# One fused two-layer decoder on one core: the rounding of the ternary weights moves from VectorE to ScalarE, and the drain of the first attention is put in another order

## The chip, the core and the metric

The kernel runs on one core of a Trainium2 chip as a single program. Its engines run side by side and meet at semaphores: TensorE (PE; its weight loads are PEld), VectorE (DVE), ScalarE (ACT), GpSimd (POOL) and SyncE (SP), which only issues transfers here. The metric is the device time of the core in microseconds (us), the median of several runs.

## The reference

Input x is 8 batches of 128 rows of 256; ctx has the same shape. The program is a decoder of two layers, each with three blocks, and every block adds its result to x after a layer norm of its input. All data is float32. The change lies at the end of the first block and in the second and third:

```python
x = x + _L0_attn_ref(_layernorm(x, axis=-1), ...)          # 16 heads, rope, causal softmax
x = x + _L0_xattn_ref(_layernorm(x, axis=-1), ctx_2048, ctx_2048)
x = x + _L0_ffn_ref(_layernorm(x, axis=-1), L0_ffn_w1, L0_ffn_w2)
...
def _L0_xattn_ref(Q, K, V):
    dk = Q.shape[1]
    x = jnp.einsum('bdn,bdm->bnm', Q, K) / sqrt(dk)
    score = jax.nn.sigmoid(x)
    out = jnp.einsum('bvn,bnm->bvm', V, score)
    return out
...
def _weight_quant(w):
    scale = 1.0 / jnp.clip(jnp.mean(jnp.abs(w)), EPS)
    return jnp.clip(jnp.round(w * scale), -1.0, 1.0) / scale
```

So the second block is an attention whose scores (256 x 256 per batch, contracted over the 128 rows) go through a sigmoid, with no softmax. The third is a feed-forward from 256 to 1024 and back, with a gelu between. Both of its weight matrices are rounded to -1, 0 or 1 after a division by their mean magnitude, and its activations are rounded to 8 bits row by row. The blocks of layer 1 (a slot attention, a masked attention, a gated feed-forward) come after them and are not touched.

## The kernel before, in words

**Tiles.** x stays in SBUF as 128 rows by 8 batches by 256. A "half" is four batches, HB = 4. A norm of a half is `vector_stats` on VectorE (L106 to L111: four statistics, four aggregates, one add of epsilon), one power on GpSimd (L117), and `vector_apply` on VectorE (L123, one instruction for each batch). PSUM has eight banks of 128 x 512, named in pairs as `bank_pair0` to `bank_pair3`.

**First attention** (`semantic_attention`). It is a software pipeline written by hand: every engine runs its own `step(p, c, proj, attn, tail, more)` for head pair p (0 to 7) and half c (0 or 1). One step projects q, k and v for (p, c), does softmax attention of the step before, and multiplies the step before that with the output weights. Pairs 1 to 6 run in a hardware loop; steps (7, 0), (7, 1) and (8, 0) are written out. **Step (8, 0) is the drain**: it has no projection. TensorE does there the scores of the last heads (L762), turns ctx with 16 transposes into banks 0 to 3 (L825), turns the probabilities of the two heads (`turn`, L769, into PT, bank 6) and mixes them with v (`mix`, L779, into OO, bank 7). It also multiplies two halves of the output for the step before (`project_out(0)` and `(1)`, L800, into banks 4 and 5; 12 matmuls of the program each). ScalarE does the exponentials (L533), copies the turned probabilities (L540), copies ctx (L586) and copies each mixed head twice (`copy_mixed`, L552 and L554; the second copy is the high part of a split in two). GpSimd divides by the row sums (L460). VectorE makes the low part (`output_low`, L664) and adds the output to x (`residual`, L669).

**Second block** (`cross_and_ternary`). TensorE computes `score(b)` (L1024) into bank 0 or 1, and ScalarE puts it through the sigmoid (`gate(b)`, L902). TensorE multiplies with the turned ctx (`mix(b)`, L1036) into bank 6 or 7, two batches to a bank, and VectorE adds a bank to x (`residual(j)`, L954). The last two output halves of the first attention, `last_output(0)` and `(1)` (L800 again, results added at L669), stand between the scores: score 0, score 1, last_output 0, score 2, last_output 1, score 3, and then the mixes. They wait for `output_low` of both heads.

**Ternary weights.** `ternary(dve, i, k)` (L305 to L313) rounds matrix i in three passes over 128 x 2048 on VectorE: scale and add the constant MAGIC, subtract MAGIC and take the minimum with 1, take the maximum with -1 into `w_ternary`. Matrix 0 has its passes at the ends of steps (7, 0), (7, 1) and (8, 0). Matrix 1 has all three in VectorE's part of the second block, around the norm of the second half and ahead of `residual(0)`. `add_up_weights` (L569) has summed their magnitudes on ScalarE long before.

**Third block.** After the norm of a half VectorE finds each row's largest magnitude and scale (L960 to L965), ScalarE rounds the rows (`round_rows`, L909), TensorE turns them (L1045), ScalarE copies them out (L913), TensorE multiplies with the first matrix (`go_up`, L1057), and ScalarE applies the gelu (L921). The hidden rows go the same way (L970 to L977 on VectorE, L1066, L930, and `go_down`, L1077).

Order on every engine is the order in which this code is written: there is no scheduler.

## Time and profile before

| | |
|---|---|
| median of 3 runs | 898.41 us (897.57 to 899.76) |
| the profiled execution: its own time | 900.42 us |
| its span in the trace | 898.6 us |
| PE busy | 822.8 us, 92% |
| DVE busy | 701.8 us, 78% |
| ACT busy | 579.7 us, 65% |
| POOL busy | 504.2 us, 56% |
| mean granted clock of TensorE | 0.979 of full speed |

The profiled execution took 900.42 us by the same clock as the runs, 1.8 us more than its span and 2.0 us more than the median. Busy shares are averages over six blocks with different limits, so they do not tell what bounds the stretch that is changed. That stretch lies between about 256 and 330 us from the span's start, and has to be read in order of time. In the timelines, "x8" after a matmul counts instructions as the hardware records them: a float32 matmul of the program is two of them.

### The profile page before, as it was taken

The page shows a single profiled execution, that of the slowest core. Times are in us where ns is not written, and L with a number is a line of the kernel's source. Part 1 is how long each engine was busy: PE and PEld are TensorE (multiplying, and loading weights), DVE is VectorE, ACT ScalarE, POOL GpSimd, SP SyncE. Part 2 cuts the span into 40 slices and gives each one's busy share as a digit, 9 for nine tenths or more (in the row PEclk, how much of TensorE's full clock was granted, in tenths as well). Part 3 has the DMA queues.
Part 4 walks back from the last instruction along what each step waited for, and adds up shares of the span by engine and source line. Part 5 has one row for each costly group of instructions (what it writes and reads, how often), then busy time and mean ns, then how long its engine had stood idle before and what let it go on. Part 6 is the DMA issues. An engine that isn't in the chain of part 4 may idle for free. (4 is left out here: it accounts for less than half of the span.)

```text
span 898.6 us, 17031 instructions
## 1 busy us (share of the span) xinstructions
PE 822.8 (92%) x5691; PEld 696.4 (77%) x5694; DVE 701.8 (78%) x1140; ACT 579.7 (65%) x1400; POOL 504.2 (56%) x441
## 2 busy tenths in 40 slices
PE   5799999999999867789999999999999998788798
PEld 4688888888888746677888888888888887666587
DVE  6767867867877788688888888888988885799633
ACT  5566566566566465557776777677777774776432
POOL 4576576576585100347666667676777765485000
PEclk9899999999999989899999999999999998899999
DMA  9210110110100000101001010101010000300001
GB/s 299 89 48 1 47 47 0 47 47 0 47 13 1 1 1 1 58 1 39 22 0 58 0 58 0 58 0 58 0 58 0 13 1 1 104 1 2 1 1 47
DMA packets 9272, 28.56 MB, mean 32 GB/s; under 512 B 1520, under 2 KB 6192, under 8 KB 7056
## 3 DMA queue, kind: packets, MB, share of 16 engines
q1 hardware_dynamic: 9232, 28.04, 8.9%
q8 instruction: 24, 0.39, 0.2%
q14 instruction: 16, 0.13, 0.0%
HBM read 26.98 MB, written 1.05 MB: 31 GB/s over the span
## 5 line engine op out<-in xcount | busy, mean ns | idle before, releaser
L156 PE MATMUL bank_pair<-xT_hi,a_w_hi 128*128 128x512 f32 x256 | 111.5, 435 | 1.5 <-DVE xT_lo L147 1.5
L156 PE MATMUL bank_pair<-xT_lo,a_w_hi 128*128 128x512 f32 x256 | 102.7, 401 | 0.0
L156 PE MATMUL bank_pair<-xT_hi,a_w_lo 128*128 128x512 f32 x256 | 102.6, 401 | 0.0
L156 PE MATMUL bank_pair<-a_w_hi,xT_hi 128*128 128x256 f32 (+1 forms) x256 | 92.2, 360 | 5.6 <-POOL a_w_lo L1209 3.6
L1228 POOL TENSOR_TENSOR a_swapped<-a_swapped,rope 128x512 f32<-128x512 f32 x64 | 88.4, 1401 | 10.3 <-ACT a_swapped L1302 10.3
L456 POOL TENSOR_TENSOR a_swapped<-a_swapped,rope 128x512 f32<-128x512 f32 x32 | 49.9, 1560 | 67.3 <-ACT a_swapped L564 67.3
L156 PE MATMUL bank_pair<-a_w_hi,xT_lo 128*128 128x256 f32 (+1 forms) x256 | 86.2, 337 | 0.0
L156 PE MATMUL bank_pair<-a_w_lo,xT_hi 128*128 128x256 f32 (+1 forms) x256 | 86.1, 336 | 0.0
L117 POOL TENSOR_TENSOR ln_rstd<-ln_var_eps,ln_power 128x4 f32<-128x4 f32 x12 | 13.6, 1132 | 94.7 <-DVE ln_var_eps L111 94.6
L563 ACT ACTIVATE a_swapped<-bank_pair 32x512 f32<-32x512 f32 x32 | 18.9, 591 | 67.5 <-PE bank_pair L156 61.1
L533 ACT ACTIVATE og<-bank_pair,a_nmax 128x128 f32<-128x128 f32 x128 | 45.1, 378 | 24.2 <-DVE a_nmax L624 24.2
L156 PEld LDWEIGHTS bank_pair<-xT_hi,a_w_hi 128*128 128x128 f32 x256 | 49.5, 193 | 12.5 <-DVE a_qT L1423 4.4
L156 PEld LDWEIGHTS bank_pair<-xT_hi,a_w_lo 128*128 128x128 f32 x256 | 49.1, 192 | 12.0
L156 PEld LDWEIGHTS bank_pair<-a_w_hi,xT_hi 128*128 128x128 f32 x256 | 48.3, 189 | 11.6 <-issue 4.5
L1466 DVE RECIPROCAL a_enz<-bank_pair 128x256 f32<-128x256 f32 x32 | 53.9, 1726 | 3.5 <-PE bank_pair L1632 3.5
L1240 POOL TENSOR_TENSOR slot_rms<-slot_mean_eps,ln_power 128x8 f32<-128x8 f32 x15 | 24.6, 1637 | 54.0 <-DVE slot_mean_eps L1507 54.0
L156 PEld LDWEIGHTS bank_pair<-xT_lo,a_w_hi 128*128 128x128 f32 x256 | 49.6, 194 | 6.3
L1308 ACT ACTIVATE a_v<-bank_pair 128x256 f32<-128x256 f32 x64 | 24.7, 387 | 45.2 <-PE bank_pair L156 36.5
L624 DVE TENSOR_REDUCE a_nmax<-bank_pair 128x4 f32<-128x512 f32 x32 | 22.0, 691 | 39.3 <-PE bank_pair L762 39.1
L156 PEld LDWEIGHTS bank_pair<-a_w_hi,xT_lo 128*128 128x128 f32 x256 | 48.0, 188 | 5.7
L156 PEld LDWEIGHTS bank_pair<-a_w_lo,xT_hi 128*128 128x128 f32 x256 | 48.3, 189 | 3.7
L648 DVE SCALAR_TENSOR_TENSOR a_swapped<-bank_pair,a_pair_scale,rope 32x512 f32<-32x512 f32 x64 | 48.2, 754 | 0.9
(283 smaller groups left out, 2657.9 us busy)
## 6 DMA issues: line engine op xcount, KB each, us to landing
slot_w_raw<-in_w SPq DMA_DIRECT2D x8, 1280.0 KB, 5.4
a_w_raw<-in_w SPq DMA_DIRECT2D x7, 1024.0 KB, 4.7
x_ffn_w<-in_ffn_w SPq DMA_DIRECT2D x2, 1024.0 KB, 9.4
x<-in_x SPq DMA_DIRECT2D x2, 512.0 KB, 5.5
a_w_raw<-in_w SPq DMA_DIRECT2D x2, 512.0 KB, 7.2
ctx<-in_ctx SPq DMA_DIRECT2D x1, 1024.0 KB, 16.5
out<-x SPq DMA_DIRECT2D x4, 256.0 KB, 2.6
f_gate_f<-in_ffn_gate SPq DMA_DIRECT2D x1, 704.0 KB, 4.3
```

The source lines that it names most:

```text
L117: pool.tensor_tensor(self.rstd[:, mine], self.var_eps[:, mine], self.power[:, mine], ALU.pow).then_inc(self.rstd_ready, 1)
L156: last = pe.matmul(out, w, x, start=(kts[0] == 0 and i == 0), stop=(kts[-1] == KT - 1 and i == len(passes) - 1))
L456: pool.tensor_tensor(sw, sw, rope0[:, 2:3, :].to_broadcast([128, HB, S]), ALU.mult).then_inc(sine_done, 1)
L533: last = act.activation(probs[e][:, b, :], SC[e][:, b * 128:(b + 1) * 128], ACT.Exp, bias=nmax[e][:, b:b + 1], accum_out=rsum[e][:, b:b + 1])
L563: act.activation(sw[64:96, :], bank[96:128, :], ACT.Copy)
L624: dve.tensor_reduce(nmax[e][:, :], SC[e][:, :].rearrange("p (b t) -> p b t", b=HB), AX.X, ALU.max, negate=True).then_inc(maxed, 1)
L648: last = dve.scalar_tensor_tensor(out=sw[o0:o1], in0=src[i0:i1], scalar=pair_scale[i0:i1, e:e + 1], in1=rope0[i0:i1, 1:2, :].to_broadcast( ...
L1228: pool.tensor_tensor(sw, sw, rope1[:, 1:2, :].to_broadcast([128, HB, S]), ALU.mult).then_inc(sine_done, 1)
L1240: pool.tensor_tensor(rms[:, :, :], mean_eps[:, :, :], norm.power[:, :].rearrange("p (e b) -> p e b", e=2), ALU.pow).then_inc(rms_done, 1)
L1308: act.activation(v[c][:, b, :], PROJ[(4 + b) % 3][:, 0:256], ACT.Copy)
L1466: dve.reciprocal(enz[c][:, part].rearrange("p b e m -> p (b e m)"), AUX[:, i * 256:(i + 1) * 256]).then_inc(enz_ready, 1)
```

## The change

1. **Ternary weights.** `ternary_round` (ScalarE, scale and add MAGIC, in place), `ternary_clip` (VectorE, both bounds in one pass around MAGIC, in place) and `ternary_back` (ScalarE, subtract MAGIC into `w_ternary`) take the place of the three passes on VectorE. Both roundings stand in step (7, 0) of ScalarE, the two clips at the ends of steps (7, 0) and (7, 1) of VectorE, `ternary_back(0)` in step (7, 1), and `ternary_back(1)` behind the eight gates.
2. **Drain.** `project_out(0)` stands ahead of `turn(0)`; the second head is mixed into bank 6 and no longer waits for the copy of the first; the copies of ctx are spread on ScalarE; `output_low(1)` stands ahead of `vector_apply`.
3. **Second block.** Both `last_output` stand ahead of all scores; four score banks in place of two; `residual(0)` ahead of `vector_apply(1, 1)`.
4. **Gelu table.** A gelu of 16 columns that nobody reads stands behind `ternary_back(1)`.

```diff
@@ -295,22 +295,29 @@
...
         mean_done = sem("x0_mean")
-        rounding = sem("x0_rounding")
+        w_rounded = sem("x0_w_rounded")
+        w_clipped = sem("x0_w_clipped")
+        w_back = sem("x0_w_back")
...
-        def ternary(dve, i, k):
...
-            dve.wait_ge(rounding, 3 * i + k) if i or k else dve.wait_ge(mean_done, 2)
-            if k == 0:
-                dve.tensor_scalar(w_round[:, :], w_f[:, i, :], recip[:, i:i + 1], MAGIC, ALU.mult, ALU.add).then_inc(rounding, 1)
-            elif k == 1:
-                dve.tensor_scalar(w_round[:, :], w_round[:, :], MAGIC, 1.0, ALU.subtract, ALU.min).then_inc(rounding, 1)
-            else:
-                dve.tensor_scalar(w_ternary[:, i, :], w_round[:, :], -1.0, None, ALU.max).then_inc(rounding, 1)
+        def ternary_round(act, i):
...
+            act.wait_ge(mean_done, 2)
+            act.activation(w_f[:, i, :], w_f[:, i, :], ACT.Copy, scale=recip[:, i:i + 1], bias=MAGIC).then_inc(w_rounded, 1)
...
+        def ternary_clip(dve, i):
...
+            dve.wait_ge(w_rounded, i + 1)
+            dve.tensor_scalar(w_f[:, i, :], w_f[:, i, :], MAGIC + 1.0, MAGIC - 1.0, ALU.min, ALU.max).then_inc(w_clipped, 1)
...
+        def ternary_back(act, i):
...
+            act.wait_ge(w_clipped, i + 1)
+            act.activation(w_ternary[:, i, :], w_f[:, i, :], ACT.Copy, bias=-MAGIC).then_inc(w_back, 1)
@@ -343,6 +350,7 @@
...
             proj_bank = lambda c, k: PROJ[(6 * c + k) % 4]
+            mix_bank = lambda proj, e: OO if proj or e == 0 else PT
@@ -372,7 +380,8 @@
...
-            pool_part, act_part, dve_part, pe_part = cross_and_ternary(st, {"qk": qk[0], "w_raw": w_raw, "qk_odd": qk_odd, "v": v[0], "swapped": swapped})
+            pool_part, act_part, dve_part, pe_part = cross_and_ternary(st, {"qk": qk[0], "w_raw": w_raw, "qk_odd": qk_odd, "v": v[0], "swapped": swapped,
+                                                                      "q_scale": q_scale, "logit": logit})
@@ -549,7 +558,7 @@
...
                             hold(act, out_lo, p, 2, c - 2, e)
-                            act.activation(oT[e][:, :], OO[:, :], ACT.Copy).then_inc(mix_evac, 1)
+                            act.activation(oT[e][:, :], mix_bank(proj, e)[:, :], ACT.Copy).then_inc(mix_evac, 1)
@@ -578,13 +587,22 @@
...
                             split_high(p, V)
+                        def copy_ctx(j):
+                            act.wait_ge(ctx_turned, j + 1)
+                            act.activation(ctxT[:, :, j * 256:(j + 1) * 256],
+                                           banks[j][:, :].rearrange("p (k n) -> p k n", k=KT), ACT.Copy).then_inc(ctx_evac, 1)
+                        if attn and not proj:
+                            copy_ctx(0)
...
                         if attn and not proj:
-                            for j in range(B // 2):
-                                act.wait_ge(ctx_turned, j + 1)
-                                act.activation(ctxT[:, :, j * 256:(j + 1) * 256],
-                                               banks[j][:, :].rearrange("p (k n) -> p k n", k=KT), ACT.Copy).then_inc(ctx_evac, 1)
+                            copy_ctx(1)
+                            copy_ctx(2)
+                        if isinstance(p, int) and (p, c) == (PAIRS - 1, 0):
+                            ternary_round(act, 0)
+                            ternary_round(act, 1)
+                        if isinstance(p, int) and (p, c) == (PAIRS - 1, 1):
+                            ternary_back(act, 0)
@@ -600,6 +618,8 @@
...
                             copy_mixed(1)
+                        if attn and not proj:
+                            copy_ctx(3)
@@ -699,15 +719,14 @@
...
                         if isinstance(p, int) and p == PAIRS - 1:
-                            ternary(dve, 0, c)
+                            ternary_clip(dve, c)
...
                             output_low(0)
+                            output_low(1)
                             norm.vector_apply(dve, 1, 0)
-                            output_low(1)
-                            ternary(dve, 0, 2)
@@ -772,11 +791,12 @@
...
                             hold(pe, v_evac, p, 2, c - 1, 1)
-                            hold(pe, mix_evac, p, 2, c - 1, e - 1)
+                            if proj or e == 0:
+                                hold(pe, mix_evac, p, 2, c - 1, e - 1)
...
                             for b in range(HB):
-                                last = pe.matmul(OO[:, b * S:(b + 1) * S], v[h][:, b, e * 128:(e + 1) * 128],
+                                last = pe.matmul(mix_bank(proj, e)[:, b * S:(b + 1) * S], v[h][:, b, e * 128:(e + 1) * 128],
@@ -825,9 +845,10 @@
...
                                 t.then_inc(ctx_turned, 1)
+                            project_out(0)
...
                             turn(0)
-                        if tail and only in (None, 0):
+                        if tail and only in (None, 0) and not (attn and not proj):
@@ -856,7 +877,7 @@
...
             gates = [spare["qk"][i // 2][i % 2][:, :].rearrange("p (k n) -> p k n", k=2) for i in range(4)]
-            SC, OO = banks[0:2], banks[6:8]
+            SC, OO = banks[0:4], banks[6:8]
@@ -899,7 +920,7 @@
...
                         act.wait_ge(mixed, (b - HB) // 2 + 1)
-                    act.activation(gates[b % HB][:, :, :], SC[b % 2][:, :].rearrange("p (k n) -> p k n", k=2),
+                    act.activation(gates[b % HB][:, :, :], SC[b % HB][:, :].rearrange("p (k n) -> p k n", k=2),
@@ -932,6 +953,8 @@
...
                     gate(b)
+                ternary_back(act, 1)
+                act.activation(spare["q_scale"][:, :], spare["logit"][:, :], ACT.Gelu_apprx_tanh)
@@ -983,11 +1006,8 @@
...
                 norm.vector_stats(dve, 1, 1)
-                ternary(dve, 1, 0)
+                residual(0)
                 norm.vector_apply(dve, 1, 1)
-                ternary(dve, 1, 1)
-                ternary(dve, 1, 2)
-                residual(0)
@@ -1016,12 +1036,12 @@
...
                     pe.wait_ge(norm.xn_ready, B + b + 1)
-                    if b >= 2:
-                        pe.wait_ge(gated, b - 1)
+                    if b >= HB:
+                        pe.wait_ge(gated, b - HB + 1)
...
                     for n in range(KT):
-                        last = pe.matmul(SC[b % 2][:, n * 256:(n + 1) * 256], norm.xn[:, b, n * 128:(n + 1) * 128],
+                        last = pe.matmul(SC[b % HB][:, n * 256:(n + 1) * 256], norm.xn[:, b, n * 128:(n + 1) * 128],
@@ -1048,7 +1068,7 @@
...
                     if t == 0:
-                        pe.wait_ge(rounding, 3)
+                        pe.wait_ge(w_back, 1)
@@ -1069,17 +1089,17 @@
...
                     if t == 0:
-                        pe.wait_ge(rounding, 6)
+                        pe.wait_ge(w_back, 2)
...
                     last.then_inc(down, 1)
+                for j in range(2):
+                    last_output(j)
...
                     score(b)
-                    if b in (1, 2):
-                        last_output(b - 1)
```

**TensorE, from the turned ctx to the mixes of the second block.** `og0` and `og1` are the probabilities of the two heads, `ogT_hi`/`ogT_lo` the split mixed heads. Before:

```order
L825 MATMUL bank_pair1<-ident,ctx 128x128 x8
L769 MATMUL bank_pair3<-ident,og0 128x128 x4
L800 MATMUL bank_pair2<-a0_w_hi,ogT_hi0 128x256 x2
...
L779 MATMUL bank_pair3<-a0_probsT1,gate_odd 128x128 x4
L1024 MATMUL bank_pair0<-ctx,x_norm 128x256 x4
L800 MATMUL bank_pair2<-a0_w_hi,ogT_hi0 128x256 x2
...
L1024 MATMUL bank_pair0<-ctx,x_norm 128x256 x2
L1036 MATMUL bank_pair3<-a0_qT0,ctxT 128x256 x2
```

With the change:

```order
L845 MATMUL bank_pair1<-ident,ctx 128x128 x8
L820 MATMUL bank_pair2<-a0_w_hi,ogT_hi0 128x256 x2
...
L788 MATMUL bank_pair3<-ident,og0 128x128 x4
...
L799 MATMUL bank_pair3<-a0_probsT1,gate_odd 128x128 x4
L820 MATMUL bank_pair2<-a0_w_hi,ogT_hi0 128x256 x2
...
L1044 MATMUL bank_pair0<-ctx,x_norm 128x256 x4
L1044 MATMUL bank_pair1<-ctx,x_norm 128x256 x4
L1056 MATMUL bank_pair3<-a0_qT0,ctxT 128x256 x2
```

The first output half stands ahead of the turned head, and both late output halves (24 matmuls) ahead of four scores that now stand together.

**VectorE, from the first norm of the second block to its first residuals.** Before:

```order
L664 TENSOR_TENSOR ogT_lo0<-ogT0,ogT_hi0 128x512
L123 TENSOR_SCALAR x_norm<-x,ln_mean_var,ln_rstd 128x256 x4
L664 TENSOR_TENSOR ogT_lo1<-ogT1,ogT_hi1 128x512
L313 TENSOR_SCALAR w_ternary<-x0_ffn0_w_round 128x2048
L669 TENSOR_TENSOR x<-x,bank_pair2 128x512 x2
...
L309 TENSOR_SCALAR x0_ffn0_w_round<-x0_ffn0_w,x0_ffn0_w_recip 128x2048
L123 TENSOR_SCALAR x_norm<-x,ln_mean_var,ln_rstd 128x256 x4
L311 TENSOR_SCALAR x0_ffn0_w_round<-x0_ffn0_w_round 128x2048
L313 TENSOR_SCALAR w_ternary<-x0_ffn0_w_round 128x2048
L954 TENSOR_TENSOR x<-x,bank_pair3 128x512 x2
```

With the change:

```order
L684 TENSOR_TENSOR ogT_lo0<-ogT0,ogT_hi0 128x512
L684 TENSOR_TENSOR ogT_lo1<-ogT1,ogT_hi1 128x512
L123 TENSOR_SCALAR x_norm<-x,ln_mean_var,ln_rstd 128x256 x4
L689 TENSOR_TENSOR x<-x,bank_pair2 128x512 x2
...
L977 TENSOR_TENSOR x<-x,bank_pair3 128x512
L123 TENSOR_SCALAR x_norm<-x,ln_mean_var,ln_rstd 128x256 x4
L977 TENSOR_TENSOR x<-x,bank_pair3 128x512
```

Four passes over 128 x 2048 are gone from here, and the first residual stands ahead of the norm.

**ScalarE in step (7, 0) and behind the gates.** With the change:

```order
L549 ACTIVATE a0_probsT0<-bank_pair3 128x512
L310 ACTIVATE x0_ffn0_w<-x0_ffn0_w,x0_ffn0_w_recip 128x2048 x2
L572 ACTIVATE a0_swapped1<-bank_pair1 32x512
...
L923 ACTIVATE a0_kT1<-bank_pair1 128x512
L320 ACTIVATE w_ternary<-x0_ffn0_w 128x2048
L957 ACT_TABLE_LOAD
L957 ACTIVATE a0_q_scale<-a0_logit 128x16
L930 ACTIVATE a0_w_raw<-x_norm,f0_inv 128x256 x4
```

Three large instructions and a small one are added at these two places (the fourth large one stands in step (7, 1)); the table load stood ahead of the first gelu and now stands ahead of the rounding of the rows.

## Rows read from the trace of the kernel before

**Rows 1.** The page's busy time by engine.

```profile
PE 822.8 (92%) x5691; PEld 696.4 (77%) x5694; DVE 701.8 (78%) x1140; ACT 579.7 (65%) x1400; POOL 504.2 (56%) x441
```

**Rows 2.** Timeline of TensorE (start us, duration us, idle before and its releaser).

```profile
285.09 1.91 PE L825 MATMUL bank_pair<-ident,ctx 128*128 128x128 f32 x16
288.57 0.65 PE L769 MATMUL bank_pair<-ident,og 128*128 128x128 f32 x4 [1.56 <-POOL og L460]
288.98 0.48 PE L800 MATMUL bank_pair<-a_w_hi,ogT_hi 128*128 128x256 f32 x2
...
291.94 0.60 PE L769 MATMUL bank_pair<-ident,og 128*128 128x128 f32 x4
292.37 1.06 PE L779 MATMUL bank_pair<-a_probsT,gate_odd 128*128 128x128 f32 x8
294.21 1.13 PE L779 MATMUL bank_pair<-a_probsT,gate_odd 128*128 128x128 f32 x8 [0.78 <-ACT ogT L552]
296.98 3.44 PE L1024 MATMUL bank_pair<-ctx,x_norm 128*128 128x256 f32 x8 [1.64 <-DVE x_norm L123]
...
305.06 1.03 PE L1036 MATMUL bank_pair<-a_qT,ctxT 128*128 128x256 f32 x4
...
309.57 3.88 PE L1024 MATMUL bank_pair<-ctx,x_norm 128*128 128x256 f32 x16 [0.90 <-DVE x_norm L123]
```

**Rows 3.** Short windows: busy time of each engine, then TensorE's granted clock, DMA.

```profile
288.00:290.00 2.00, 1.43 (x12) 1.44 (x13) 0.18 (x1) 1.32 (x6) 1.64 (x3) 1.00 0.00 0
...
298.00:300.00 2.00, 2.00 (x7) 1.57 (x5) 1.64 (x2) 0.76 (x2) 0.00 (x0) 0.50 0.00 0
300.00:302.00 2.00, 2.00 (x14) 1.91 (x14) 0.00 (x0) 0.60 (x1) 0.00 (x0) 0.80 0.03 8
```

**Rows 4.** Timeline of VectorE, drain and second block.

```profile
287.21 0.18 DVE L630 RECIPROCAL a_rinv<-a_rsum 128x4 f32<-128x4 f32 x1 [0.98 <-ACT og L533]
...
290.69 0.69 DVE L669 TENSOR_TENSOR x<-x,bank_pair 128x512 f32<-128x512 f32 x1 [1.91 <-PE bank_pair L800]
...
292.86 1.40 DVE L106 BATCH_NORM_STATS2 ln_stats<-x 128x6 f32<-128x256 f32 x4
...
294.76 0.69 DVE L664 TENSOR_TENSOR ogT_lo<-ogT,ogT_hi 128x512 fp32r<-128x512 f32 x1
...
304.39 0.69 DVE L669 TENSOR_TENSOR x<-x,bank_pair 128x512 f32<-128x512 f32 x1 [1.60 <-PE bank_pair L800]
...
306.92 1.28 DVE L309 TENSOR_SCALAR x_ffn_w_round<-x_ffn_w,x_ffn_w_recip 128x2048 f32<-128x2048 f32 x1
309.10 1.38 DVE L123 TENSOR_SCALAR x_norm<-x,ln_mean_var,ln_rstd 128x256 f32<-128x256 f32 x4 [0.91 <-POOL ln_rstd L117]
310.40 1.22 DVE L311 TENSOR_SCALAR x_ffn_w_round<-x_ffn_w_round 128x2048 f32<-128x2048 f32 x1
```

**Rows 5.** Timeline of VectorE, from the first residual of the second block.

```profile
312.80 1.28 DVE L954 TENSOR_TENSOR x<-x,bank_pair 128x512 f32<-128x512 f32 x2
314.11 1.41 DVE L106 BATCH_NORM_STATS2 ln_stats<-x 128x6 f32<-128x256 f32 x4
```

**Rows 6.** Timeline of ScalarE, the first row from 18 us, the others from step (7, 0) on.

```profile
18.77 1.92 ACT L569 ACTIVATE x_ffn_w_round<-x_ffn_w 128x2048 f32<-128x2048 f32 x1 [0.33 <-DMA x_ffn_w<-in_ffn_w]
...
257.02 0.60 ACT L540 ACTIVATE a_probsT<-bank_pair 128x512 f32<-128x512 f32 x1
261.48 0.59 ACT L563 ACTIVATE a_swapped<-bank_pair 32x512 f32<-32x512 f32 x1 [3.86 <-PE bank_pair L156]
...
293.46 0.60 ACT L552 ACTIVATE ogT<-bank_pair 128x512 f32<-128x512 f32 x1 [0.29 <-PE bank_pair L779]
...
296.65 1.28 ACT L606 ACT_TABLE_LOAD   x1
...
320.33 1.71 ACT L909 ACTIVATE a_w_raw<-x_norm,f_inv 128x256 f32<-128x256 f32 x4 [6.24 <-DVE f_back L965]
...
327.73 1.71 ACT L909 ACTIVATE a_w_raw<-x_norm,f_inv 128x256 f32<-128x256 f32 x4
```

## The prediction

> **What bounds the kernel now.** The busy shares come first: TensorE works 92% of the span, no other engine over 78% [rows 1]. A share is a mean over the blocks, so I read next the timeline of TensorE where the change lies. Before the drain it has no gap. In the drain and the second block it waits 1.56 us for GpSimd's division, 0.78 us for ScalarE's copy of the first mixed head, and 1.64 us for VectorE's norm [rows 2]. The short windows show a second loss there. The granted clock is 1.00 up to 290 us, and after those three gaps it is 0.50 (1.2 GHz) from 298 to 300 and 0.80 on the mean of the next two microseconds [rows 3]. The eight records of scores 0 and 1 take 3.44 us, while the sixteen of scores 4 to 7 take 3.88 us at full clock [rows 2].
>
> The timeline of VectorE shows what ends last. It adds the last half of the first attention at 304.39 and has its statistics of that half done at 306.92. Then it passes over the ternary weights, normalises at 309.10 after a wait for GpSimd, passes twice more, and adds the first residual of the second block only at 312.80 [rows 4, 5]. That residual's two mixes started at 305.06 [rows 2] and need 1.72 us (below). So the result lay in PSUM from about 307.0 and VectorE was the late one by 5.8 us. From 314.11 on everything hangs on VectorE: ScalarE is idle for 6.24 us before it can round the rows at 320.33 [rows 5, 6]. **The place to forecast is therefore one instant: the start of the statistics for the third block, 314.11 us before** [rows 5]. What follows is one chain with the same instructions, and it should move as a block.
>
> **The change, part by part.** The unit prices at full clock, all from these rows. An output half is 12 matmuls in the 1.5 us from 288.98 to where the second begins (both end at 291.94, so 2.96 for two). A turned head is 0.43 (291.94 to 292.37). Four scores are 3.5 (sixteen records in 3.88 us less the 0.4 drain of the last), so 0.86 each. A mix of the second block has the same matmuls in number and shape, so 0.86 too. From the start of an output half to VectorE's addition of it pass 1.71 us (288.98 to 290.69) [rows 2, 4].
>
> *First rounding, step (7, 0).* ScalarE gets two passes over 128 x 2048. The nearest row is the Abs pass of the same size, 1.92 us, so 3.84 us for two [rows 6]. They start when `copy_turned(0)` ends at 257.62, and ScalarE has 3.86 us until it is wanted at 261.48 [rows 6]. I cost them at 0; TensorE's long projections hide them. The cover is thin: a pass with a scale pointer that takes 0.1 us more makes ScalarE 0.2 us late, and behind it wait the swap, GpSimd's sine, VectorE's addition and the next scores. Bounds 0 and +0.5 us. The page "ScalarE: Activation LUTs" of the Trainium skill (What ACT_TABLE_LOAD costs) adds about 93 ns for each pointer operand and lets neighbours overlap by as much; by that the two would take 3.88 us, and the sum would stay the same.
>
> *Clips and `ternary_back(0)`.* VectorE's passes at the ends of steps (7, 0) and (7, 1) are replaced one for one: 0. `ternary_back(0)` falls into the same wait of ScalarE one step later, which now holds one pass in place of two: 0.
>
> *Drain.* `project_out(0)` needs only the exponentials of the first head, done by 287.21 [rows 4], and TensorE's turned ctx, issued by 287.0. It starts about 287.2 and ends at 288.7, just when the division that `turn(0)` waited for is done (288.57). So 1.4 us of the 1.56 us gap are filled. `turn(0)`, `project_out(1)` and `turn(1)` follow without a gap, and the first mix starts at 290.98, not 292.37. The second mix needs only its turned head copied: it starts at about 291.95, not 294.21, so 2.3 us earlier. ScalarE copies the first mixed head 1.09 us after its mix starts [rows 2, 6], at 292.07; at 0.6 us each its four copies end at about 294.5. VectorE's statistics end 1.90 us after their start (292.86 to 294.76); their start moves by 1.4 to 291.5, their end to 293.4. Then `output_low(0)` lies at 293.4 to 294.1 and `output_low(1)` at 294.5 to 295.2 (0.69 each) [rows 4].
>
> *Last outputs ahead.* `last_output(0)` starts at 294.2. Its low part of the second head comes last and finds 295.2 in time. Both halves end at 297.15, and the second is added at 297.4 to 298.0. Before, that addition started at 304.39 [rows 4]. The four scores follow: 297.15 to 300.6. The sigmoid's table load, 1.28 us [rows 6], ends at about 296.3 and is hidden. The two mixes end at 302.3, and 0.2 us later the result is there: **302.5 in place of about 307.0, 4.5 us earlier.** Of these 4.5 us some 2.9 are gaps that are filled (five gaps before, one of about 1.3 us left) and 1.6 the stretch at half clock.
>
> *Passes out of the second block.* Between 307.0 and 314.11 VectorE spent 7.1 us. Now, at 302.5, it has long finished its statistics (298.0 + 1.9), GpSimd its power, and it has nothing else to do. It adds (0.6), normalises four batches (1.38), adds the second bank (0.7; its mixes end at 304.0, so it is there) and starts the statistics at 305.3. That is 2.8 us in place of 7.1: **4.3 us.** The three passes that left are 1.28 + 1.22 + 1.2 = 3.7 us; the rest is the order and a shorter wait for GpSimd. TensorE wants the first normalised batch at 304.0 and gets it at 303.6.
>
> *Behind the gates.* ScalarE ends its eighth gate near 308.4. One pass (1.92), the table load (1.28) and the small gelu (0.2) take it to 311.8. The rows can be rounded at 305.3 + (320.33 - 314.11) = 311.5. So ScalarE may be 0.3 us late here, but the next rounding waits for VectorE at 319.0 and finds ScalarE free, as the table load is no longer before the gelu: 0. The same page says that a switch to another table set costs 1.38 us of drain on top of the load; by that ScalarE would start at 313.2. Before, the load ended and its first activation started without such a gap, so I keep 0, and the bound is +1.4 us.
>
> **Sum.** 4.5 + 4.3 = 8.8 us; start of the statistics 305.3 in place of 314.11. I take 8.7 for small lateness on ScalarE. The profiled execution of 900.42 us would become 891.7. The median of the runs is 2.0 us lower, 898.41, so the forecast for it is **889.7 us**.
>
> **Rivals.**
> - *TensorE falls to half clock in the new order too.* For: it did so after gaps of 1.56, 0.78 and 1.64 us [rows 2, 3]. Against: one gap of 1.56 us alone did not bring it down (1.00 in 288 to 290), and only one of about 1.3 us is left ahead of the last outputs. If it falls for as long as before, 3.5 us of full-rate work takes 1.75 us more, now all on the path: 891.4 us. The page "TensorE: Matmul & The Clock Gate" (HAM oscillation) says that bursts parted by waits are each begun at the slow rate, which is this case; the row at 288 to 290 speaks against it for a single short gap. 20%.
> - *ScalarE is the late one.* The two roundings overrun (0.5), or the table switch brings the 1.4 us into the chain of the rows: 890.2 to 891.6. For: 0.02 us of slack in step (7, 0). Against: the later rounding has over 5 us of room. 10%.
> - *The gain is smaller because VectorE's passes were only cover.* If the mixes end later than I place them (each microsecond of TensorE there now costs one), only the 3.7 us of the passes stay: 894.7 us. Against: before, the passes ended 5.8 us after the mixes. 4%.
> - *Slower.* The last outputs now stand ahead of all scores, so everything from 294.2 to 310.9 hangs on TensorE without cover: 16.7 us of full-rate work. If the clock stays at 0.50 for all of it, it costs 16.7 us more and takes back the 8.7: 906.4. The change turns into a loss once more than 8.7 us of that work runs at half rate. Before, the slow stretch here was no longer than some 4 us [rows 3]. 2%.
> - *The change does nothing that counts*: within 2.7 us of before. It needs 6 us or more of half-rate work, or a new wait of that size. 3%.
>
> **How the numbers follow.** My forecast, full clock and ScalarE in time, has 61%. 0.3% (2.7 us) is about what a measurement of this kernel can tell from no change. All cases but the last two are faster than that: 0.95 faster, 0.03 same, 0.02 slower. The range begins at 888.0, as gaps may fill better than I place them (the remaining 1.3 us) and a median moves by some 0.5 us. It ends at 892.6, which takes in the half-clock case with 0.5 us of lateness on ScalarE and leaves out the last three rivals.
>
> **What would show it.** Right: statistics of the third block near 305.3; `project_out(0)` at 287.2; the last output added near 297.4; a granted clock of 1.00 from 294 to 304; ScalarE's two rounding passes over before 261.5 and no gap of TensorE behind them; the distance from those statistics to the end of the program as before, 584.5 us (898.6 - 314.11). Wrong: a window at 0.50 between 294 and 302; a wait of TensorE for scores in step (7, 1); ScalarE busy when the second rows are ready; or a distance to the end that has changed, which would mean that a later block did not just move.

## The result

The changed kernel takes **893.73 us** (median of 8 runs, 888.77 to 895.23); the kernel before, beside it, 898.56 us (8 runs, 897.57 to 900.12). The ratio is 0.9935, with a 95% interval of 0.9920 to 0.9951. So it is faster by 4.8 us. The forecast was 889.7 us in a range of 888.0 to 892.6: the direction is right, the time lies 1.1 us outside.

The profiled execution took 893.98 us, with a span of 892.2 us. TensorE's timeline of the changed kernel, same columns as [rows 2]; the profile's lines are about 20 higher than before (L820 is `project_out` and `last_output`, L788 a turned head, L799 the mixes of the first block, L1044 and L1056 scores and mixes of the second):

```profile
289.58 2.01 PE L799 MATMUL bank_pair<-a_probsT,gate_odd 128*128 128x128 f32 x16
292.71 0.51 PE L820 MATMUL bank_pair<-a_w_hi,ogT_hi 128*128 128x256 f32 x2 [1.12 <-DVE ogT_lo L684]
...
295.69 3.61 PE L1044 MATMUL bank_pair<-ctx,x_norm 128*128 128x256 f32 x16
299.14 1.03 PE L1056 MATMUL bank_pair<-a_qT,ctxT 128*128 128x256 f32 x4
```

One gap of 1.12 us is left of the three in [rows 2], the two mixes follow each other, and sixteen records of scores take 3.61 us. The short windows of the same stretch, as in [rows 3], show a granted clock of 1.00:

```profile
288.00:290.00 2.00, 2.00 (x19) 2.00 (x19) 0.81 (x2) 1.70 (x4) 0.87 (x3) 1.00 0.00 0
...
298.00:300.00 2.00, 2.00 (x11) 1.75 (x10) 0.47 (x6) 1.41 (x3) 1.01 (x1) 1.00 0.00 0
300.00:302.00 2.00, 2.00 (x11) 1.76 (x10) 0.93 (x2) 0.00 (x0) 0.00 (x0) 1.00 0.00 0
```

VectorE's timeline, which answers to [rows 4, 5]:

```profile
291.97 0.69 DVE L684 TENSOR_TENSOR ogT_lo<-ogT,ogT_hi 128x512 fp32r<-128x512 f32 x1
293.12 0.69 DVE L684 TENSOR_TENSOR ogT_lo<-ogT,ogT_hi 128x512 fp32r<-128x512 f32 x1 [0.46 <-ACT ogT_hi L563]
...
295.18 1.40 DVE L689 TENSOR_TENSOR x<-x,bank_pair 128x512 f32<-128x512 f32 x2
...
301.07 0.69 DVE L977 TENSOR_TENSOR x<-x,bank_pair 128x512 f32<-128x512 f32 x1 [2.57 <-PE bank_pair L1056]
301.68 1.38 DVE L123 TENSOR_SCALAR x_norm<-x,ln_mean_var,ln_rstd 128x256 f32<-128x256 f32 x4
...
303.68 1.41 DVE L106 BATCH_NORM_STATS2 ln_stats<-x 128x6 f32<-128x256 f32 x4
```

VectorE now waits 2.57 us for TensorE's mixes; before it was the late one. The third block's statistics begin at 303.68, not 314.11. Of these 10.43 us, 1.56 were there before the drain: the last row maximum of step (8, 0) stands at 283.40 in place of 284.96, and 1.45 of that at the first row maximum already (29.73, 31.18), where the start-up differs from execution to execution. So the change gave **8.9 us in this pair of executions; the forecast said 8.8**.

But the end came only 6.4 us earlier (span 892.2 to 898.6). About 4 us of the lead went in blocks that the change does not touch: 2.6 of them in the causal block (the masked attention of layer 1), the other 1.4 between 304 and 757 us, not traced further. In the causal block, from one block's statistics to the next, the two losses, with the clock in windows at the same places:

```profile
775.60 1.39 DVE L106 BATCH_NORM_STATS2 ln_stats<-x 128x6 f32<-128x256 f32 x4
...
813.15 1.07 DVE L106 BATCH_NORM_STATS2 ln_stats<-x 128x6 f32<-128x256 f32 x3
...
839.11 1.08 DVE L106 BATCH_NORM_STATS2 ln_stats<-x 128x6 f32<-128x256 f32 x3
```

```profile
787.00:791.00 4.00, 3.80 (x31) 2.88 (x32) 3.93 (x5) 2.77 (x7) 1.57 (x3) 0.57 0.00 0
831.00:835.00 4.00, 4.00 (x22) 3.17 (x14) 0.68 (x2) 2.35 (x4) 0.00 (x0) 0.57 0.02 4
```

Two stretches at TensorE's lower level (1.2 GHz) lie there, and the distances are 37.55 and 25.96 us. Both are longer than in the profile before (36.59 and 24.37 us), which has no such stretch there. Was that the price of the change, or the luck of an execution? The experiments ask this first.

ScalarE's timeline, which answers to [rows 6] (L310 the roundings, L572 the swap, L320 `ternary_back`, L957 the gelu's table, L930 the rounding of rows):

```profile
255.96 3.89 ACT L310 ACTIVATE x_ffn_w<-x_ffn_w,x_ffn_w_recip 128x2048 f32<-128x2048 f32 x2
259.92 0.59 ACT L572 ACTIVATE a_swapped<-bank_pair 32x512 f32<-32x512 f32 x1
...
306.75 1.90 ACT L320 ACTIVATE w_ternary<-x_ffn_w 128x2048 bf16<-128x2048 f32 x1
308.66 1.28 ACT L957 ACT_TABLE_LOAD   x1
309.96 0.22 ACT L957 ACTIVATE a_q_scale<-a_logit 128x16 f32<-128x16 f32 x1
310.08 1.69 ACT L930 ACTIVATE a_w_raw<-x_norm,f_inv 128x256 f32<-128x256 f32 x4
...
317.30 1.71 ACT L930 ACTIVATE a_w_raw<-x_norm,f_inv 128x256 f32<-128x256 f32 x4 [1.35 <-DVE f_back L988]
```

### The profile page after: what moved, and what is told of

It reads as the page before. It is cut to its first block and busy times, and to the rows that moved or that the text cites. A ratio compares the mean times of both kernels' runs of the same rounds, so it can differ in the third digit from the quotient of the medians.

```text
span 892.2 us, 17035 instructions
## 1 busy us (share of the span) xinstructions
PE 823.3 (92%) x5694; PEld 697.1 (78%) x5694; DVE 696.6 (78%) x1136; ACT 587.5 (66%) x1405; POOL 503.8 (56%) x441
## 5 line engine op out<-in xcount | busy, mean ns | idle before, releaser
L572 ACT ACTIVATE a_swapped<-bank_pair 32x512 f32<-32x512 f32 x32 | 18.9, 591 | 60.7 <-PE bank_pair L156 55.0
```

The lines of the kernel that those rows point to most:

```text
L572: act.activation(sw[64:96, :], bank[96:128, :], ACT.Copy)
```

## The experiments

All were timed in five rounds, in four batches on three chips, with the kernel before beside them: 898.64 us is the median of its 89 runs in all (895.6 to 903.5). Its medians by batch were 900.06, 898.61, 898.45 and 898.09 us; the ratios are against those. "The measure" below is the distance from the last row maximum of step (8, 0) to the third block's statistics. It leaves out the start-up and all blocks from the third on: 29.15 us in the profile of before, 20.28 us after.

### Both kernels again

> The kernel before once more, unchanged. Theory LATER CLOCK (the change saves its 8.8 us up to the statistics of the third block, and later blocks that it does not touch lose some of it at TensorE's half clock): runs within 1.5 us of 898.5, and a trace whose half-clock windows lie where they lay before (20 to 36, 296 to 302, 320 to 332, 366 to 384, 752 to 776). Theory CHANCE (the spread of 888.8 to 895.2 belongs to every kernel): some runs of it now lie 3 us or more away from 898.5.

> The changed kernel once more, unchanged. LATER CLOCK: again a spread of some 6 us with the fastest near 889, and a trace that starts the statistics of the third block 8.8 us earlier than before counted from step (7, 1), while what it loses behind that goes with windows at half clock after 330 us. CHANCE: a median of 889.7 within 1 us and a spread under 3 us.

Measured: 898.81 us (895.6 to 901.22, 12 runs) and 891.21 us (889.53 to 892.2, 6 runs; ratio 0.9898, 0.9880 to 0.9915). Neither theory was met in full: the changed kernel's runs spread over 2.7 us, not 6, at 891.2, not 889.7, and of the 30 runs of the kernel before only one (903.5) lay 3 us or more from 898.5. The traces tell more. The kernel before, unchanged, in its second profile, TensorE in the drain:

```profile
288.87 0.66 PE L769 MATMUL bank_pair<-ident,og 128*128 128x128 f32 x4 [1.56 <-POOL og L460]
...
294.50 1.13 PE L779 MATMUL bank_pair<-a_probsT,gate_odd 128*128 128x128 f32 x8 [0.78 <-ACT ogT L552]
297.28 1.99 PE L1024 MATMUL bank_pair<-ctx,x_norm 128*128 128x256 f32 x8 [1.65 <-DVE x_norm L123]
...
303.69 1.03 PE L1036 MATMUL bank_pair<-a_qT,ctxT 128*128 128x256 f32 x4
```

The gaps are those of [rows 2] to 0.01 us, and yet the eight records of scores take 1.99 us, not 3.44. **The same three gaps are followed by the lower clock in one execution and not in the next.** The measure is 27.47 us here, 1.68 less than in the first profile. So the local gain without a stretch is 27.47 - 20.28 = 7.2 us, and the rest of the 8.9 was one execution's stretch.

In the changed kernel's second profile the two stretches of the causal block are not there (same windows; then VectorE's statistics):

```profile
787.00:791.00 4.00, 3.68 (x50) 2.95 (x51) 3.95 (x5) 2.77 (x6) 2.63 (x4) 1.00 0.00 0
831.00:835.00 4.00, 4.00 (x35) 2.94 (x34) 0.00 (x0) 2.27 (x5) 0.00 (x0) 1.00 0.01 4
```

```profile
775.43 1.40 DVE L106 BATCH_NORM_STATS2 ln_stats<-x 128x6 f32<-128x256 f32 x4
...
812.00 1.40 DVE L106 BATCH_NORM_STATS2 ln_stats<-x 128x6 f32<-128x256 f32 x4
...
836.36 1.41 DVE L106 BATCH_NORM_STATS2 ln_stats<-x 128x6 f32<-128x256 f32 x4
```

36.57 and 24.36 us: the lengths of before. So the loss of 2.6 us does not come with every execution of the change. Where a stretch falls matters too: `before_again` has one at 831 us (0.57 in 831 to 835), 12 us behind the second of its statistics, and that part still took 24.38 us; in the first profile of the changed kernel the stretch lay 18 us behind them and cost 1.6.

### Each half of the change alone

`ternary_only` has the new rounding, clip and back passes and the gelu's table, and the old order; `order_only` has the rest.

```diff
 ternary_only, against the kernel before
-                            ternary(dve, 0, c)
+                            ternary_clip(dve, c)
...
-                            ternary(dve, 0, 2)
...
-                ternary(dve, 1, 0)
-                ternary(dve, 1, 1)
-                ternary(dve, 1, 2)
```

```diff
 order_only, against the changed kernel
-                            ternary_round(act, 0)
-                            ternary_round(act, 1)
...
-                            ternary_clip(dve, c)
+                            ternary(dve, 0, c)
...
-                ternary_back(act, 1)
```

> Only the ternary weights move to ScalarE (with the gelu table load); drain, score banks and last outputs stay. By my sum VectorE starts the statistics of the third block when its norm is done and two residuals are added: 305.12 + 1.9 + 1.0 (GpSimd without a rival) + 1.4 + 1.3 = 310.8 in place of 314.11, 3.3 us earlier: 895.2. LATER CLOCK: that local gain, and any distance to it lies in half-clock windows behind 330 us. Theory PART (one part of the change harms later work, such as the tables or the weights written by ScalarE): if it is this part, the later loss of 3 to 4 us is here too and the time is 898 or more.

> Only the order, the banks and the last outputs change; the ternary weights stay on VectorE, with one pass ahead of the first residual (under its wait for the mixes) and two ahead of the second (2.45 us that are not covered): 8.8 - 2.45 = 6.4 us earlier, 892.1. LATER CLOCK: that local gain, with a loss behind it in half-clock windows that need not equal that of the full change. PART: if the order is the harmful part, 895.5 or more, with the same place of loss as in the changed kernel.

Measured: 896.53 us (ratio 0.9960, 0.9946 to 0.9975) and 894.59 us (0.9938, 0.9920 to 0.9956). VectorE's last row maximum and the statistics, first of `ternary_only`, then of `order_only`:

```profile
283.51 1.28 DVE L637 TENSOR_REDUCE a_nmax<-bank_pair 128x4 f32<-128x512 f32 x2
...
309.31 1.40 DVE L106 BATCH_NORM_STATS2 ln_stats<-x 128x6 f32<-128x256 f32 x4
```

```profile
284.87 1.27 DVE L632 TENSOR_REDUCE a_nmax<-bank_pair 128x4 f32<-128x512 f32 x2
...
307.54 1.41 DVE L106 BATCH_NORM_STATS2 ln_stats<-x 128x6 f32<-128x256 f32 x4
```

25.80 us for the passes alone, with the half-clock stretch (0.57 in 295 to 299 us), so to be read against 29.15: 3.35 us. 22.67 us for the order alone, which has no such stretch. Against 29.15 that is 6.5 us, against 27.47 4.8 us. Like with like, 3.35 and 4.8 us add up to 8.2 where both together give 7.2, so about 1 us is saved by either half alone and only once. The expected 3.3 us for the passes came out. For the order, 6.4 us had been counted with the stretch in it; without it the gain is 4.8, and the total was 2.5 us over the expected 892.1. Theory PART falls: from the third block's statistics to the end the two halves took 584.2 and 584.9 us, as before (584.5).

### The changed kernel twice more

> The changed kernel once more, nothing edited. Theory A (the change itself takes 7.2 us away for sure, 8.9 us where an execution of the kernel before has TensorE's half clock in the drain, and the rest of the time varies from execution to execution with the number and place of half-clock stretches in the untouched blocks): from the last row maximum of step (8,0) to the third block's statistics 20.3 us as in both executions so far; the total anywhere between 888.8 and 895.2, the span of the runs so far, its median 890 to 894. Theory B (the changed kernel has a fixed loss of some 4 us in later blocks): the causal block is again 1.0 us longer in one place and 1.6 us in another, and the median is 893.7.

> The changed kernel once more, nothing edited, beside the three kernels below. Theory A (the local gain is fixed, the rest varies with the half-clock stretches): 20.3 us from the last row maximum of step (8,0) to the third block's statistics, the total in 888.8 to 895.2, its median 890 to 894.

Measured: 891.28 us (6 runs, 889.41 to 893.4; ratio 0.9926, 0.9903 to 0.9949) and 892.01 us (6 runs, 889.8 to 895.71; 0.9934, 0.9910 to 0.9958). The measure is 20.28 and 20.29 us: the same in four profiles to 0.01 us. In `after_third` the causal block is as long as in `after_again`; in `after_fourth` only one of its two parts is longer (25.91 us). Theory B, a fixed loss, falls. From the third block's statistics to the end, the four profiles of the changed kernel took 588.5, 585.4, 585.2 and 582.5 us and the two of before 584.5 and 584.0, so one execution lost 4 us there and another gained 2. **All 26 runs of the changed kernel have a median of 891.7 us, against 898.6 for the 89 of before: 7.0 us, by a measure that gives 7.2.** Every run lists its mean granted clock: the changed kernel's two at 0.984 took 888.77 and 889.09 us, one at 0.987 889.80, and its five at 0.975 to 0.977 took 893.47 to 895.71. Four of those five are among the eight runs of the first comparison, whose median is 2 us higher. Whether that was chance or something of that batch or chip is not shown.

### The last outputs back between the scores

```diff
-                for j in range(2):
-                    last_output(j)
                 for b in range(HB):
                     score(b)
+                    if b in (1, 2):
+                        last_output(b - 1)
```

> The changed kernel with the two projections of the last output put back between the cross attention's scores. Theory A (outputs ahead of the scores are worth the wait of the second half's normalisation for them): scores(0), scores(1) come ahead of the first projection again, so that the last residual additions come 1.3 us of matmul later for the first and about 2 us later for the second; the third block's statistics 1.5 to 2.0 us later, 21.8 to 22.3 us behind the last row maximum instead of 20.3, and the total 1.5 to 2 us over the changed kernel's beside it. Rival (four score banks alone did it, the outputs' place is free): 20.3 us and no difference.

Measured: 894.63 us (12 runs), 3.35 us over `after_third` beside it; the measure is 24.04 us. TensorE's scores and a short window behind their start:

```profile
294.43 3.15 PE L1044 MATMUL bank_pair<-ctx,x_norm 128*128 128x256 f32 x8 [2.73 <-DVE x_norm L123]
```

```profile
296.00:298.00 2.00, 2.00 (x7) 1.65 (x6) 0.00 (x0) 0.89 (x2) 0.00 (x0) 0.50 0.03 8
```

Without the outputs in it, the wait for the norm is one gap of 2.73 us, and in this execution the half clock followed. From the first score to the first mix this order takes 8.03 us, where the two profiles of before, with the same order, took 8.08 with the stretch and 6.41 without. So the stretch cost 1.6 us here, and some 2.1 of the 3.76 are the order's, against 1.5 to 2.0 expected. The total missed its 1.5 to 2 us, and the rival (no difference) falls. That the new place of the outputs also keeps the clock up is likely but rests on one profile of this run.

### A third pass in step (7, 0)

```diff
+                            act.wait_ge(mean_done, 2)
+                            act.activation(w_round[:, :], w_f[:, 0, :], ACT.Copy, scale=recip[:, 0:1], bias=MAGIC)
                             ternary_round(act, 0)
                             ternary_round(act, 1)
```

> The changed kernel with one more ScalarE pass over the 128x2048 weights (1.9 us, its result unused) ahead of the two rounding passes in step (7,0). Theory A (two passes fill ScalarE's wait in this step to the last tenth of a microsecond, so that a third one delays everything behind it): the last row maximum in step (8,0) comes 1.5 to 1.9 us later, and the total is 1.5 to 2 us over the changed kernel's. Rival (TensorE does not wait for these copies, ScalarE has room behind the wait as well): under 0.5 us.

Measured: 893.87 us (12 runs), 2.6 us over `after_third`. ScalarE of this kernel, then VectorE's row maximum ahead of the step and the next one:

```profile
256.51 2.00 ACT L603 ACTIVATE x_ffn_w_round<-x_ffn_w,x_ffn_w_recip 128x2048 f32<-128x2048 f32 x1
258.41 3.89 ACT L310 ACTIVATE x_ffn_w<-x_ffn_w,x_ffn_w_recip 128x2048 f32<-128x2048 f32 x2
262.32 0.59 ACT L572 ACTIVATE a_swapped<-bank_pair 32x512 f32<-32x512 f32 x1
```

```profile
250.49 1.53 DVE L646 TENSOR_REDUCE a_nmax<-bank_pair 128x4 f32<-128x512 f32 x2 [2.49 <-PE bank_pair L783]
...
268.76 0.69 DVE L646 TENSOR_REDUCE a_nmax<-bank_pair 128x4 f32<-128x512 f32 x1 [0.94 <-PE bank_pair L783]
```

From the row maximum ahead of the step to the next one are 18.27 us here, 16.44 in the changed kernel and 16.45 before. So two passes are free, and the third, 1.90 us, costs 1.83, all but the 0.07 us that were left. The cover was as thin as the prediction said, and it held. The total rose by more than the 1.5 to 2 us expected; its 12 runs spread over 7 us.

### Matmuls in TensorE's waits

If the lost time is the clock's, it should come back when TensorE's long waits are filled. `fed` is the changed kernel with matmuls whose result nobody reads, in seven waits, of which two are shown:

```diff
+        def fill(pe, bank, n):
+            for _ in range(n):
+                pe.matmul(bank[:, 0:256], ident_h[:, :], mask_h[:, :, :].rearrange("p i n -> p (i n)"), start=True, stop=True)
...
+                fill(pe, banks[4], 10)
                 turn_rows(0)
                 turn_rows(1)
                 go_up(0)
                 go_up(1)
+                fill(pe, banks[4], 30)
                 turn_rows(2)
```

> The changed kernel with matmuls whose result nobody reads (bf16, 256 columns, about 0.11 us each at full clock) put into seven of TensorE's waits: 22 before the first scores, 10 and 30 before the rows of the ternary feed-forward are turned, 18 before its seventh turn, 17 before the first turn of the slots, 16 before the slot block's last turn, 32 before the causal block. None is longer than the wait it stands in at full clock. Theory A (TensorE's clock falls to half behind such waits, and each stretch costs some 1 to 1.7 us of the later chain): the stretches at 29, 319, 340, 357, 746 and 760 us are fewer, the mean granted clock is 0.985 or more instead of 0.976 to 0.984, and the total is 3 to 8 us under the changed kernel's beside it. Rival 1 (the fall of the clock does not hang on these waits): the same clock and the same time, or up to 1 us more. Rival 2 (where the clock is at half already, the added matmuls take twice as long and run over the wait): slower by 1 to 5 us.

Measured: **886.34 us** (5 runs, 884.29 to 887.94; ratio 0.9863, 0.9839 to 0.9887), 4.9 us under `after_third` beside it, mean clock 0.994 to 0.996. TensorE in the third block (L207 is the filling):

```profile
310.01 1.25 PE L207 MATMUL bank_pair<-mask_h,ident_h 128*128 128x256 bf16 x10
311.53 1.45 PE L1070 MATMUL bank_pair<-ident,a_w_raw 128*128 128x128 f32 x8 [0.27 <-ACT a_w_raw L935]
...
314.69 3.44 PE L207 MATMUL bank_pair<-mask_h,ident_h 128*128 128x256 bf16 x30
318.77 1.46 PE L1070 MATMUL bank_pair<-ident,a_w_raw 128*128 128x128 f32 x8 [0.65 <-ACT a_w_raw L935]
```

The waits of 1.36 and 3.92 us ahead of the two turns are 0.27 and 0.65 us now, and the turns stand as far behind the third block's statistics as in `after_again` (7.34 and 14.58 us), so the filling delayed nothing. Windows of `after_again`, then of `fed`:

```profile
318.00:324.00 6.00, 5.37 (x24) 3.33 (x24) 4.50 (x11) 4.28 (x10) 0.00 (x0) 0.72 0.00 0
338.00:344.00 6.00, 4.56 (x27) 4.07 (x28) 5.63 (x16) 1.55 (x3) 0.17 (x1) 0.72 0.00 0
745.00:753.00 8.00, 6.95 (x37) 5.81 (x38) 1.58 (x6) 3.48 (x6) 5.95 (x5) 0.57 0.00 0
```

```profile
318.00:324.00 6.00, 4.52 (x31) 3.01 (x30) 5.74 (x14) 5.53 (x12) 0.00 (x0) 1.00 0.00 0
338.00:344.00 6.00, 4.51 (x39) 4.11 (x40) 5.79 (x14) 2.71 (x6) 0.00 (x0) 1.00 0.00 0
745.00:753.00 8.00, 7.17 (x65) 6.66 (x66) 4.39 (x9) 1.46 (x4) 4.67 (x10) 1.00 0.01 1
```

The clock stays at its upper level at three places where it had fallen in all four profiles of the changed kernel. The page "TensorE: Matmul & The Clock Gate" of the Trainium skill (HAM oscillation) says that bursts parted by waits are begun at the slow rate; that fits here, where 0.72 and 0.57 became 1.00 once the waits were filled. The waits of the page's example are longer than the gap of 1.56 us that was followed by 1.00 in the kernel before, so that gap was weaker evidence against the page than the prediction took it for.

`fed_late` has only the last two groups, `fed_more` has three edits more than `fed`:

```diff
-                                fill(pe, SC[0], 22)
+                                fill(pe, SC[0], 36)
...
+                        if is_first(p, c):
+                            fill(pe, AA[0], 18)
                         if proj:
                             scores(0)
...
+                    fill(pe, banks[0], 12)
                     norm.tensor(pe, 5, 0, first=0)
```

> The changed kernel with only the last two groups of unread matmuls, 16 before the slot block's last turn and 32 before the causal block. Theory A (each stretch goes with the wait right ahead of it): the two stretches of 6.8 us at 746 and 760 us go or shrink, the four or five ones before 380 us stay, the mean clock is 0.986 to 0.990, and the total is 2 to 4 us under the changed kernel's beside it. Rival (what keeps the clock up is the work of the whole kernel, not of the place): the stretches come elsewhere, and the time is the same.

> The kernel fed with its first group made longer (36 instead of 22, since that wait is 4.3 us and 1.8 us of it were left), and two more groups: 18 before the slot block's first scores (a wait of 2.6 us ahead of a half-clock stretch at 368 us) and 12 before the last normalisation's turns (a wait of 1.8 us ahead of one at 818 us). Theory A (each stretch goes with the wait ahead of it): the stretches at 30, 368 and 818 us go, the mean granted clock is 0.997 or more, and the total is 1.5 to 4 us under fed's 886.3. Rival (these stretches cost nothing of the last chain, or come anyway): no difference from fed.

Measured: 890.56 us for `fed_late`, 1.45 us under `after_fourth` beside it, less than the 2 to 4 expected. Its profile shows 1.00 from 740 to 748 and from 754 to 764 us, and half clock at six places elsewhere: the stretch goes with the wait ahead of it. The two places are not worth the same. From VectorE's four instructions on `og` behind the last slot step (L1520, L1524 here) to the causal block's first norm 10.12 us pass, 1.79 less than in `after_again`; from there to the next statistics 18.43, only 0.35 less. Against `after_fourth`, whose two stretches there are half as long, it is 0.43 and 0.01. `fed_more` took 886.54 us (5 runs, on another chip than `fed`), the same as `fed`; its rival was right. The stretches at 30, 368 and 818 us are gone, but two others came, at 742 and 824 us.

### The kernel before with the same filling

The same `fill` lines at the same places of the kernel before: the seven groups of `fed` in `fed_before`, the nine of `fed_more` in `fed_more_before`.

> The kernel before with the same seven groups of unread matmuls as the kernel fed. Theory A (the change takes 7.2 us away locally, 8.9 where the drain runs at half clock, and the rest is the clock's): with the clock held up by the same matmuls in both, the later blocks take the same time, and this kernel takes 7.2 to 8.9 us more than fed, 893.5 to 895.2 us at fed's 886.3; that is some 4 to 5 us under the kernel before. Theory B (the changed kernel loses a fixed part of its gain in later blocks): it takes only 4 to 6 us more than fed, 890 to 892 us.

> The kernel before with the nine groups of unread matmuls of fed_more, beside fed_more_again on the same chip. Theory A (the gain at full clock is the local 7.2 us, and it reaches the end): from the last row maximum of step (8,0) to the third block's statistics 27.5 us against 20.3; this kernel's median is 6.5 to 8 us over that of fed_more_again. Theory B (between 1 and 2 us of the local gain are given back behind the place in every execution): 27.5 against 20.3 as well, but the medians 5 to 6 us apart.

> The kernel fed_more once more, nothing edited, for the comparison with fed_more_before. Either theory: the median at 885.5 to 887.5 us, mean granted clock 0.996 to 0.998, 20.3 us from the last row maximum of step (8,0) to the third block's statistics.

Measured: `fed_before` 892.27 us (6 runs, ratio 0.9936, 0.9914 to 0.9957), 5.9 us over `fed`, which ran in another batch on another chip; `fed_more_before` 895.04 us (12 runs, 893.25 to 902.06), 9.8 us over `fed_more_again` with 885.28 us (4 runs; ratio to before 0.9860, 0.9843 to 0.9876). VectorE of `fed_before`, then of `fed`:

```profile
282.57 1.27 DVE L628 TENSOR_REDUCE a_nmax<-bank_pair 128x4 f32<-128x512 f32 x2
...
310.03 1.41 DVE L106 BATCH_NORM_STATS2 ln_stats<-x 128x6 f32<-128x256 f32 x4
```

```profile
283.92 1.28 DVE L648 TENSOR_REDUCE a_nmax<-bank_pair 128x4 f32<-128x512 f32 x2
304.19 1.41 DVE L106 BATCH_NORM_STATS2 ln_stats<-x 128x6 f32<-128x256 f32 x4
```

27.46 and 20.27 us: 7.2 again, with the clock at 1.00 in both. The totals do not decide. The first pair's 5.9 us is what Theory B expected (4 to 6), the second pair's 9.8 is over what either expected (5 to 6 and 6.5 to 8). Nor was the clock equal: the runs of `fed_more_before` have 0.987 to 0.998, those of `fed_more_again` 0.996 to 0.998. The two of each at 0.998 lie some 8.5 us apart. So a loss of 1 or 2 us behind the place is not ruled out by these pairs. What speaks for the 7.2 us reaching the end are the 26 and 89 runs above, 7.0 us apart.

## Why the prediction was right on the place and off in the total

*First rounding*: 0 us, as forecast. Two passes took 3.89 us, and the next swap followed 0.07 us later. The estimate of 3.88 us from the Trainium skill's page "ScalarE: Activation LUTs" (What ACT_TABLE_LOAD costs), 93 ns for the pointer included, agrees with the trace.

*Drain and last outputs*: right in each step, except that the "five gaps" are three in [rows 2]; 1.56, 0.78 and 1.64 us less the 1.12 that is left are the 2.9 us counted. Put on before's clock by the 1.56 us above, the last outputs start at 294.27 (forecast 294.2), the second is added at about 297.45 (297.4), and the first residual at 302.63 (302.5). The clock was 1.00 from 294 to 304 as forecast, in the four profiles of the changed kernel; so this rival fell.

*Passes out of the second block*: 2.61 us from the first residual to the statistics, forecast 2.8.

*Behind the gates*: as far behind the statistics as before, 6.22 us, the rows would have been rounded from 309.90 on; they were from 310.08. So ScalarE was 0.2 us late (forecast 0.3), and at the second rounding it waited 1.35 us for VectorE: 0. The same page of the Trainium skill has 1.38 us of drain at a change of tables, which is not in the trace: the load ends at 309.94, and the next activation starts at 309.96.

*The sum* of 8.8 us was therefore right against this one profiled execution (8.9), and its passing on to the end was the **step that failed**, in two places of the prediction. First, "of these 4.5 us some 2.9 are gaps that are filled and 1.6 the stretch at half clock": the 1.6 (measured 1.68) were counted as gained in every run. The kernel before has that stretch in one of its two profiles, so its median can't be taken to hold all of it. The profiled execution that held it was 2.0 us over the median; the prediction took the stretch off it, and then the 2.0 us as well. Without it the sum is 7.2, and the forecast 898.4 - 7.2 = 891.2 us, against 891.7 over 26 runs. Second, "what follows is one chain with the same instructions, and it should move as a block", with "a median moves by some 0.5 us" for the range. The instructions are the same, their clock is not. The runs of the changed kernel spread over 7 us, and its four medians are 893.73, 891.21, 891.28 and 892.01. The upper end of the range, 892.6, left 1.4 us above that corrected forecast; half of the first eight runs took 893.98 us or more, and their median was 893.73. The three runs shown of before lay within 2.2 us, which hid the spread. That the later 18 runs have a median of 891.3 does not make the first sum right: it had counted 1.6 us too many.

The rival on the half clock in the new order had the right cause at the wrong place: it looked for it in the drain, and it was in the blocks behind. The kernel before has such stretches there too (mean clock 0.979 in both its profiles, 0.979 to 0.987 in the four of the changed kernel); what the prediction left out is that they change from execution to execution.

What stays open: which execution gets which stretches, and whether the first eight runs, four of which had a clock of 0.977 or less against one of the 18 behind, were more than chance. The same gap was followed by one and not by another; the traces show that they differ and where, not what decides.

## What to carry to other kernels

A half-clock stretch in one profile is a term with a chance, not a sure one: look at a second profile, or count it for a part. Compare distances between two landmarks of one engine, which repeat to 0.01 us where totals spread by 7, as long as no half-clock stretch falls between them, and give the total a range at least as wide as the runs' own spread. Waits of TensorE that can't be removed can be filled with matmuls that nobody reads: with seven such groups this kernel takes 886.3 us, 5 us under the changed one and 12 under the one before.

## What the runs showed of the chip

- The mean granted clock differs between runs of one and the same program: 0.975 to 0.987 in the changed kernel's 26 runs. Its two runs at 0.975 took 895.23 and 895.71 us, its two at 0.984 took 888.77 and 889.09 us. Over all 26, a thousandth of the clock goes with some 0.6 us.
- What a stretch at 1.2 GHz costs hangs on where it falls: 1.68 us in the drain; 1.0 and 1.6 us in the causal block; nothing in `before_again` at 831 us, where the block was as long as without it; 1.8 and 0.35 us at the two places of `fed_late`.
- 22 filling matmuls of bf16, 128x256, took 2.58 us, 0.12 us each; the groups of 10 and 30 did not delay the work behind them.
